# Weights and tables of all stages loaded ahead, and the closings of attention and delta groups reordered, in a chain of nineteen stages

## The chip, the cores and the metric

One core of a Trainium2 chip runs the whole program as one launch. The metric is the device time of that launch in microseconds. It was measured three times. One further execution was profiled, and every row below is from it; its times count from the start of its span.

## The reference, cut to what matters

A tensor x of 4 x 512 x 128 floats goes through eight blocks. Each ends with a residual sum and a layernorm:

```python
x = layernorm(x + causal_attention(rmsnorm(x)) @ wo)     # 8 heads of 64, gated
x = layernorm(x + top2_of_8_experts(x))
x = layernorm(x + full_attention(rmsnorm(x)) @ w_out)    # 16 heads of 64
x = layernorm(x + x2), x2 = two layers of windowed attention and gated gelu, each on a shifted x
x = layernorm(x + linear_attention(x))                   # 16 heads of 8, with rotation
x = layernorm(x + sigmoid(xr @ W_r) * (relu(xk @ W_k)**2 @ W_v))
x = layernorm(x + gated_delta_rule(x))                   # 8 heads of 128, conv of 4 taps
x = layernorm(x + one_of_32_experts(x))
```

All of it is in float32. Every block has weights of its own, and some have tables (cosines, masks, one matrix that spreads rows), which come from DRAM.

## The kernel before, in words

x stays in SBUF as x_tok, 128 tokens of a tile on the partitions, 16 tiles, in four groups of four tiles (B = 4 sequences of N = 512 tokens, T = 4 tiles). A second copy, xn_chan, has the channels on the partitions and is what the projections read. A residual join makes it: statistics (bn_stats, bn_aggr) and normalize on VectorE, the inverse root on GpSimd, four transposes on TensorE, an evacuation on ScalarE.

The program is nineteen stages, each one block with a program for each engine and a barrier at its end. In order: the first join (L80), causal attention (L499), two of eight experts (L871), full attention (L499), then twice local attention (L1619), a join, gated GELU (L2013), a join (the last one of these is sum3), linear attention (L1238), join sum4, token mix (L1525), join sum5, delta gates (L2119), delta rule (L2229), one of 32 experts (L1076). Before a stage does anything with its loads, SP clears the semaphores of the stage before (clear_spent, L74) and issues the loads; the engines wait for them. Buffers and semaphores of a stage are given back at its end.

The order inside a stage is written out by hand. Attention runs over pairs of heads (4 causal, 8 full), with 16 steps each, one step for a tile of 128 queries; position n has the scores, maxima and exponentials of step n, the transposes of step n-2, and the products with v from n = 6 on. NORM_AT = 10 is heads_out (L831), OUT_AT = 11 the output product (L713), ADD_AT = 12 the add to x_tok (L840). A loop over pairs on the chip covers the middle; positions 12 to 27 of the last pair are written out and have the calls of closing(n) behind them. The next pair's weights are loaded by SP in a loop at L598 to L600, after ScalarE has copied the output weights (L779, position 8); ScalarE takes them at position 12 (L772), in order with its exponentials:

```python
with sp.Fori(0, pairs - 1) as pair:
    sp.wait_ge(wo_ready, pair + 1)
    sp.dma_start(w_land[:], dram[weights][bass.ds(pair + 1, 1), :, :, :]).then_inc(w_loaded, 16)
```

The class Tail (L367) has the parts of the join that attention, experts and delta rule do at their own end: statistics, root, normalize, turn (the transposes, L466) and evacuate.

The delta rule runs over 8 heads times 4 sequences, with windows of three rounds at a time: new, mid and old. Two more windows follow without new work. Its loads are norm_w, four identities, w_in, w_conv, product, decay and w_out, in this order on SP. product and decay are read from rows that the delta gates stage wrote.

## Time and profile before

| | |
|---|---|
| time, median of 3 | 2808.94 us (2808.5 to 2812.31) |
| time of the profiled execution | 2812.86 us |
| its span | 2811.1 us, 45631 instructions |
| TensorE busy | 2419.9 us, 86% |
| VectorE, ScalarE, GpSimd busy | 58%, 43%, 25% |
| mean granted TensorE clock | 0.924 of full speed |
| DMA | 37.29 MB, 13 GB/s over the span |

Busy shares are averages over nineteen stages. The clock is what was granted to TensorE; it has two levels, 0.5 (1.2 GHz) and 1.0 (2.4 GHz). Idle time of an engine that nobody waits for costs nothing.

### The profile page before, as it was taken

How to read it: one execution, taken by the hardware profiler on the slowest of the kernel's cores; microseconds unless marked ns; L12 is line 12 of the kernel's file. 1: busy time of each engine (PE TensorE's matmuls, PEld its weight loads, DVE VectorE, ACT ScalarE, POOL GpSimd, SP SyncE). 2: the span in 40 equal slices, each digit the busy share in tenths (PEclk: the TensorE clock that was granted, in tenths of full speed). 3: DMA queues.
4: the chain of work that ended last, by engine and by line, in shares of the span. 5: the costliest groups of instructions: out<-in, count | busy, mean ns of one | idle time of the engine just before them, and what ended most of it. 6: DMA issues, size and time to landing. Idle time of an engine off the chain costs nothing. (4 is left out here: it accounts for less than half of the span.)

```text
span 2811.1 us, 45631 instructions
## 1 busy us (share of the span) xinstructions
PE 2419.9 (86%) x15017; PEld 1635.7 (58%) x15017; DVE 1626.7 (58%) x3341; ACT 1199.4 (43%) x3219; POOL 698.2 (25%) x640
## 2 busy tenths in 40 slices
PE   6998897999999968997699865459999999999867
PEld 3554564455555534554356544238888888888744
DVE  2555445555555546774477645546666676766524
ACT  4553222555555535553355424214444444444312
POOL 0001001000000017771477422112233233322200
PEclk9999898999999987997699977579999999999969
DMA  0000000000000000000000000010000000001000
GB/s 25 5 4 0 23 17 10 4 4 4 4 4 4 4 17 10 1 0 11 27 2 0 2 9 15 3 42 35 2 35 34 35 1 34 35 1 36 1 18 15
DMA packets 22691, 37.29 MB, mean 13 GB/s; under 512 B 5632, under 2 KB 15904, under 8 KB 20544
## 3 DMA queue, kind: packets, MB, share of 16 engines
q1 hardware_dynamic: 22592, 36.06, 3.9%
q8 instruction: 52, 0.85, 0.1%
q14 instruction: 47, 0.39, 0.0%
HBM read 34.61 MB, written 1.18 MB: 13 GB/s over the span
## 5 line engine op out<-in xcount | busy, mean ns | idle before, releaser
L846 DVE TENSOR_REDUCE full_neg_max<-psum 128x2 f32<-128x1024 f32 x128 | 156.7, 1224 | 96.3 <-PE psum L666 95.3
L2586 ACT COPY delta_defect<-psum 128x512 f32<-128x512 f32 x160 | 93.8, 586 | 263.5 <-PE psum L2448 263.5
L2448 PE MATMUL psum<-delta_system,delta_inverse 128*128 128x128 f32 x1280 | 176.1, 280 | 16.4 <-DVE delta_inverse L2727 12.8
L2459 PE MATMUL psum<-delta_inverse,delta_defect 128*128 128x128 f32 x1280 | 174.1, 279 | 16.5 <-ACT delta_defect L2586 16.5
L2459 PEld LDWEIGHTS psum<-delta_inverse,delta_defect 128*128 128x128 f32 x1280 | 157.7, 191 | 38.7 <-ACT delta_defect L2586 36.6
L794 ACT ACTIVATE full_probs<-psum,full_neg_max 128x512 f32<-128x512 f32 x256 | 174.4, 691 | 2.1 <-DVE full_neg_max L846 2.1
L2448 PEld LDWEIGHTS psum<-delta_system,delta_inverse 128*128 128x128 f32 x1280 | 155.3, 191 | 30.1 <-DVE delta_inverse L2727 29.6
L2727 DVE SCALAR_TENSOR_TENSOR delta_inverse<-delta_inverse,psum 128x512 f32<-128x512 f32 x160 | 109.1, 682 | 108.8 <-PE psum L2459 108.8
L680 PEld LDWEIGHTS psum<-identity,full_probs 128*128 128x128 f32 x1024 | 112.8, 141 | 95.5 <-issue 90.7
L2685 DVE SCALAR_TENSOR_TENSOR delta_kq<-psum,delta_w_conv,delta_kq 128x511 f32<-128x511 f32 (+2 forms) x192 | 142.7, 744 | 40.7 <-ACT delta_kq L2563 39.5
L851 DVE COPY full_probs_t<-psum 128x512 f32<-128x512 f32 x128 | 88.5, 691 | 129.1 <-PE psum L680 129.1
L622 POOL TENSOR_TENSOR full_coef_wide<-full_inverse,full_ones 128x512 f32<-128x512 f32 x32 | 33.4, 1044 | 475.1 <-DVE full_inverse L824 475.1
L787 ACT COPY full_probs_t<-psum 128x512 f32<-128x512 f32 x128 | 75.1, 587 | 172.4 <-PE psum L680 172.3
L666 PE MATMUL psum<-full_k_chan,full_q_chan 64*128 64x512 f32 x512 | 145.8, 647 | 1.0 <-ACT full_v_tok L766 0.7
L1799 PE MATMUL psum<-local_w_qkv,local_x_now 128*128 128x512 f32 x192 | 124.7, 736 | 24.9 <-DMA local_w_qkv<-in_w_qkv_local 15.8
L692 PE MATMUL psum<-full_probs_t,full_v_tok 128*64 128x512 f32 x512 | 139.6, 624 | 6.2 <-DVE full_heads_out_t L831 6.2
L680 PE MATMUL psum<-identity,full_probs 128*128 128x128 f32 x1024 | 139.0, 279 | 0.0
L2648 POOL TENSOR_TENSOR delta_kq_decayed<-delta_kq,delta_product 128x512 f32<-128x512 f32 x64 | 80.3, 1276 | 228.1 <-DVE delta_kq L2685 228.1
L1936 ACT ACTIVATE local_probs<-psum,local_neg_max 128x192 f32<-128x192 f32 (+1 forms) x256 | 102.5, 408 | 67.5 <-DVE local_neg_max L1978 67.5
L2402 PE MATMUL psum<-xn_chan,delta_w_in 128*128 128x512 f32 x192 | 104.2, 626 | 19.5 <-DMA delta_w_conv<-in_w_conv 12.6
L2641 POOL TENSOR_TENSOR delta_d_strict<-delta_d_t,delta_identities 128x512 f32<-128x512 f32 x32 | 40.6, 1269 | 309.2 <-DVE delta_d_t L2695 309.2
L1779 POOL TENSOR_TENSOR local_norm<-local_norm,local_power 128x16 f32<-128x16 f32 x32 | 93.2, 2912 | 51.7 <-DVE local_norm L1969 51.7
(407 smaller groups left out, 5695.8 us busy)
## 6 DMA issues: line engine op xcount, KB each, us to landing
delta_product<-decay_rows SPq DMA_DIRECT2D x8, 1024.0 KB, 5.2
delta_decay<-decay_rows SPq DMA_DIRECT2D x8, 1024.0 KB, 7.4
experts_w<-in_w_experts SPq DMA_DIRECT2D x8, 384.0 KB, 3.0
full_w_land<-in_w_attn SPq DMA_DIRECT2D x8, 256.0 KB, 2.7
delta_w_in<-in_w_in SPq DMA_DIRECT2D x8, 256.0 KB, 2.5
local_w_qkv<-in_w_qkv_local SPq DMA_DIRECT2D x2, 768.0 KB, 4.3
x_tok<-in_tokens SPq DMA_DIRECT2D x4, 256.0 KB, 2.8
causal_w_land<-in_w_attn SPq DMA_DIRECT2D x4, 256.0 KB, 2.7
```

What stands on the lines that cost most here:

```text
L666: tick = nc.tensor.matmul(banks[:, h, 0:width(s)], q_chan[rows, seq % 2, bass.ts(i, P)], k_chan[rows, seq % 2, 0:width(s)], start=True, st ...
L680: tick = nc.tensor.transpose(pt_banks[:, h, bass.ts(j, P)], probs[:, s % P_RING, h, bass.ts(j, P)], core.identity[:])
L692: tick = nc.tensor.matmul(pv_bank[h * E:(h + 1) * E, first:N], v_tok[:, seq % 4, j, h * E:(h + 1) * E], probs_t[:, seq % 2, h, j, first:N] ...
L794: nc.scalar.activation(probs[:, s % P_RING, h, 0:width(s)], score_banks[s % 2][:, h, 0:width(s)], ACT.Exp, bias=neg_max[:, s % STEPS, h:h ...
L846: nc.vector.tensor_reduce(neg_max[:, s % STEPS, :], score_banks[s % 2][:, :, 0:width(s)], AX_X, ALU.max, negate=True).then_inc(max_ready, 1)
L1799: nc.tensor.matmul(free_bank[:], x_now[:, bass.ts(tile % T, P)], w_qkv[:, which, :]).then_inc(raw_ready[which], 1)
L1936: tick = nc.scalar.activation(probs[:, s % P_RING, h, W + first:2 * P], both[:, h, first:KEYS], ACT.Exp, bias=neg_max[:, t, head:head + 1] ...
L2402: tick = nc.tensor.matmul(bank[:], w_in[:, which, :], core.xn_chan[:, bass.ts(b, N)])
L2448: tick = nc.tensor.matmul(defect_bank[:, bass.ts(t, P)], x[:, t, :], w[:, t, :])
L2459: tick = nc.tensor.matmul(r_bank[:, bass.ts(t, P)], defect[:, t, :], x[:, t, :])
L2685: nc.vector.scalar_tensor_tensor(out[:, back:N], in_bank[which][:, 0:N - back], w_conv[:, which, TAPS - 1 - back:TAPS - back], out[:, back:N],
L2727: tick = nc.vector.scalar_tensor_tensor(x, x, 2.0, by_tile(r_bank), ALU.mult, ALU.subtract)
```

## The change

Eleven bundles of weights and tables, and a twelfth for the causal attention, get places in SBUF of their own and semaphores that live for the whole program (class Ahead). The first join's SP program loads the causal bundle, between the tokens and its own column. The causal attention's SP program loads the other eleven, waits for each of them to land before it goes on to the next, and only then enters its loop over pairs. All other stages find the loads done. Of what a stage loads in a loop, only the first round is in the bundle: pair 0 of an attention, experts 0 and 1, head 0. The first waits of the local and the linear attention, which were split in two, are now one wait for all. In the delta rule the four identities now come from DRAM. product and decay are loaded as before.

In the closing of an attention, statistics and root of groups 0 to 2 go two positions later, their normalize from ADD_AT + 1 to ADD_AT + 4, and the turns and evacuations of groups 1 and 2 three later. Group 3 has statistics and normalize at position 24, behind the normalize of group 2. In the delta rule the windows with new work have no part of the join any more; statistics and root of groups 0 and 1 are in the window behind them, and the last window has the rest.

The bundles, in the order of loading, with the number of loads of each: eight (4), full (1), window0 (8), gated0 (3), window1 (8), gated1 (3), linear (10), mixing (4), gates (3), rule (8), many (8).

```diff
+class Ahead:
+    def __init__(self, core, name, shapes, loads):
+        self.name, self.loads = name, loads
+        self.places_stack = ExitStack()
+        self.place = {key: self.places_stack.enter_context(
+            core.nc.sbuf_tensor(f"{name}_{key}", shape, F32, side="right")) for key, shape in shapes.items()}
...
+    def load(self, sp):
+        for key, part, source, signal in self.loads:
+            place = self.place[key][:] if part is None else self.place[key][:, part, :]
+            sp.dma_start(place, source).then_inc(self.sem[signal], 16)
+    def landed(self, sp):
+        for signal, semaphore in self.sem.items():
+            sp.wait_ge(semaphore, self.count[signal])
...
 # join
+                for a in ahead:
+                    a.load(sp)
...
 # attention
+        LAST_ADD = ADD_AT + STEPS - T
...
-                sp.dma_start(w_land[:], dram[weights][0]).then_inc(w_loaded, 16)
-                if causal:
-                    sp.dma_start(mask_f[:], dram["causal_mask"]).then_inc(constants_loaded, 16)
-                if gates:
-                    sp.dma_start(w_gates[:], dram[gates]).then_inc(constants_loaded, 16)
+                for a in ahead:
+                    a.load(sp)
+                    a.landed(sp)
                 with sp.Fori(0, pairs - 1) as pair:
...
-                    for g in groups_at(n, ADD_AT):
-                        join_up.root(pool, g)
+                    for g in groups_at(n, ADD_AT + 2):
+                        if g < B - 1:
+                            join_up.root(pool, g)
+                    if n == LAST_ADD:
+                        join_up.root(pool, B - 1)
...
-                    if n == STEPS + 1:
-                        pe.wait_ge(probs_ready, 2 * STEPS * pairs)
-                        join_up.turn(pe, 0, tail_banks[0])
-                    for g in groups_at(n, ADD_AT + 2):
-                        if g:
+                    for g in groups_at(n, ADD_AT + T + 1):
+                        if g == 0:
+                            pe.wait_ge(probs_ready, 2 * STEPS * pairs)
+                        if g < B - 1:
                             join_up.turn(pe, g, tail_banks[g])
+                    if n == LAST_ADD + 2:
+                        join_up.turn(pe, B - 1, tail_banks[B - 1])
...
-                    for g in groups_at(n, ADD_AT):
-                        dve.wait_ge(added, B * (pairs - 1) + (g + 1))
-                        join_up.statistics(dve, g)
-                    for g in groups_at(n, ADD_AT + 1):
-                        join_up.normalize(dve, g)
+                    for g in groups_at(n, ADD_AT + 2):
+                        if g < B - 1:
+                            dve.wait_ge(added, B * (pairs - 1) + (g + 1))
+                            join_up.statistics(dve, g)
+                    if n == LAST_ADD:
+                        dve.wait_ge(added, B * pairs)
+                        join_up.statistics(dve, B - 1)
+                    for g in groups_at(n, ADD_AT + T):
+                        if g < B - 1:
+                            join_up.normalize(dve, g)
+                    if n == LAST_ADD:
+                        join_up.normalize(dve, B - 1)
...
 # two of eight
-                with sp.Fori(0, X // 2) as turn:
+                with sp.Fori(1, X // 2) as turn:
...
 # linear attention, PE
-                pe.wait_ge(first_loaded, 16 * FIRST)
+                pe.wait_ge(loaded, own.count["loaded"])
...
 # delta rule, SP
-                sp.dma_start(norm_w[:], dram["norm_w"].partition_broadcast(P)).then_inc(constants_loaded, 16)
-                sp.dma_start(identities[:, 0, :], core.identity[:]).then_inc(constants_loaded, 16)
-                for t in range(1, T):
-                    sp.dma_start(identities[:, t, :], core.identity[:]).then_inc(constants_loaded, 16)
...
-                    sp.dma_start(w_in[:], dram["w_in"][src, :, :, :]).then_inc(w_in_loaded, 16)
-                    sp.dma_start(w_conv[:], dram["w_conv"][src, :, :, :]).then_inc(w_in_loaded, 16)
+                    if not isinstance(head, int):
+                        sp.dma_start(w_in[:], dram["w_in"][src, :, :, :]).then_inc(w_in_loaded, 16)
+                        sp.dma_start(w_conv[:], dram["w_conv"][src, :, :, :]).then_inc(w_in_loaded, 16)
...
 # delta rule, DVE, window(new, mid, old)
                     if old: right_side(old, 3)
+                    if not new and not mid:
+                        join_up.normalize(dve, 0)
+                        dve.wait_ge(added, B * (H - 1) + 3)
+                        join_up.statistics(dve, 2)
+                        join_up.normalize(dve, 1)
...
                     if old: gate_out(old)
+                    if not new and not mid: join_up.normalize(dve, 2)
...
-                    for g in last_of(old):
-                        dve.wait_ge(added, B * (H - 1) + (g + 1))
-                        join_up.statistics(dve, g)
-                        if g:
-                            join_up.normalize(dve, g - 1)
+                    if not new:
+                        for g in (0, 1) if mid else (3,):
+                            dve.wait_ge(added, B * (H - 1) + (g + 1))
+                            join_up.statistics(dve, g)
...
 # build
+        later = [eight, full, *windowed[0], *windowed[1], linear, mix, gates, rule, many]
+        join(core, "first", load=True, add_branch=False, rms=(ALU.add, float(np.finfo(np.float32).eps)), scale="rms_w", ahead=[causal])
+        attention(core, "causal", "w_attn0", pairs=4, causal=True, gates="w_gates", own=causal, ahead=later)
+        causal.give_back()
```

## Rows read from the trace of the kernel before

**Rows 1.** The page: granted TensorE clock, in tenths, in 40 slices.

```profile
PEclk9999898999999987997699977579999999999969
```

**Rows 2.** Timeline, start of one_of_many: start us, us, engine, line, operation, idle before.

```profile
2680.98 0.59 ACT L485 COPY xn_chan<-psum 128x512 f32<-128x512 f32 x1 [1.07 <-PE psum L466]
...
2681.83 0.10 POOL L410 MEMSET experts_join_power<- 128x4 f32 x1 [3.28 <-POOLq L67]
...
2685.95 0.34 SPq L1121 DMA_DIRECT2D experts_w_router<-in_w_router  x1
...
2694.09 6.18 PE L1136 MATMUL psum<-experts_w_router,xn_chan 128*128 128x32 f32 x28 [13.15 <-DMA experts_spread_f<-in_spread]
```

**Rows 3.** Timeline, starts of causal and full attention, GELU, linear attention.

```profile
26.49 7.00 PE L636 MATMUL psum<-causal_w_gates,xn_chan 128*128 128x8 f32 x32 [5.66 <-DMA causal_w_gates<-in_w_gates]
...
488.04 0.51 ACT L772 COPY full_w_now<-full_w_land 128x384 f32<-128x384 f32 x1 [4.70 <-DMA full_w_land<-in_w_attn]
...
1318.21 2.07 PE L2051 MATMUL psum<-xn_chan,gelu_w 128*128 x2 [6.64 <-DMA gelu_b<-in_b_gelu]
...
1700.48 5.01 PE L1332 MATMUL psum<-linear_w_qkv,xn_chan 128*128 128x384 f32 x8 [6.25 <-DMA linear_b_qkv<-in_b_qkv]
```

**Rows 4.** Timeline, starts of local attention, token mix, delta rule.

```profile
1048.60 0.62 ACT L1925 COPY local_x_now<-xn_chan 128x512 f32<-128x512 f32 x1 [2.61 <-POOL local_probs L1764]
...
1052.94 2.08 PE L1799 MATMUL psum<-local_w_qkv,local_x_now 128*128 128x512 f32 x2 [8.15 <-DMA local_w_qkv<-in_w_qkv_local]
...
1056.65 0.26 DVE L2005 CAST local_mask<-local_mask_f 128x192 bf16<-128x192 f32 x1 [13.04 <-DMA local_w_out<-in_w_out_local]
...
1058.55 1.54 POOL L1744 TENSOR_TENSOR local_part<-local_k_raw,local_table 128x512 f32<-128x512 f32 x1 [9.98 <-ACT local_k_raw L1901]
...
1784.67 1.14 ACT L1583 COPY mix_x_now<-xn_chan 128x512 f32 x2
...
1788.05 0.69 DVE L1600 TENSOR_TENSOR mix_change<-mix_x_now 128x512 f32<-128x512 f32 x1 [4.94 <-DMA mix_mu<-in_mu]
...
1856.03 0.36 SPq L2372 DMA_DIRECT2D delta_decay<-decay_rows  x1
...
1864.51 1.23 DVE L2695 TENSOR_TENSOR_SCAN delta_d_t<-delta_decay,delta_identities 128x512 f32<-128x512 f32 x1 [17.07 <-DMA delta_decay<-decay_rows]
```

**Rows 5.** Timeline, ScalarE's first work in the first join.

```profile
12.20 0.31 ACT L298 ACTIVATE first_squares<-x_tok 128x128 f32<-128x128 f32 x1 [7.13 <-DMA first_column<-in_rms_w]
```

**Rows 6.** Timeline, causal attention's loads, ScalarE's pair 1 copy, first local load.

```profile
23.31 0.34 SPq L593 DMA_DIRECT2D causal_w_land<-in_w_attn  x1
...
67.77 107.42 SPq L600 DMA_DIRECT2D causal_w_land<-in_w_attn  x3
...
79.74 0.51 ACT L772 COPY causal_w_now<-causal_w_land 128x384 f32<-128x384 f32 x1
...
1048.54 0.34 SPq L1735 DMA_DIRECT2D local_w_qkv<-in_w_qkv_local  x1
```

**Rows 7.** DMA issues at 1048 to 1060 us: count, KB each, us to landing.

```profile
local_w_out<-in_w_out_local SPq DMA_DIRECT2D x1, 256.0 KB, 4.9
```

**Rows 8.** Timeline, closing positions of the causal attention.

```profile
247.65 1.76 DVE L451 TENSOR_SCALAR x_tok<-x_tok,causal_join_moments,causal_join_rstd 128x128 f32<-128x128 f32 x4 [0.26 <-POOL causal_join_rstd L431]
...
250.15 1.37 PE L692 MATMUL psum<-causal_probs_t,causal_v_tok 128*64 128x512 f32 x4 [2.37 <-DVE causal_heads_out_t L831]
...
251.45 2.08 PE L666 MATMUL psum<-causal_k_chan,causal_q_chan 64*128 64x512 f32 x4
...
274.30 1.11 DVE L451 TENSOR_SCALAR x_tok<-x_tok,causal_join_moments,causal_join_rstd 128x128 f32<-128x128 f32 x4 [1.54 <-POOL causal_join_rstd L431]
```

**Rows 9.** Timeline, VectorE in the last windows of the delta rule.

```profile
2613.74 0.69 DVE L2727 SCALAR_TENSOR_TENSOR delta_inverse<-delta_inverse,psum 128x512 f32<-128x512 f32 x1 [2.88 <-PE psum L2459]
...
2638.12 0.69 DVE L2727 SCALAR_TENSOR_TENSOR delta_inverse<-delta_inverse,psum 128x512 f32<-128x512 f32 x1 [2.89 <-PE psum L2459]
...
2660.00 1.08 DVE L451 TENSOR_SCALAR x_tok<-x_tok,delta_join_moments,delta_join_rstd 128x128 f32<-128x128 f32 x4
```

More of the change, by code:

```diff
@@ L496, in at_least, with attention @@
         engine.wait_ge(semaphore, value)
-def attention(core, name, weights, pairs, causal=False, gates=None, tail=None):
+def attention(core, name, weights, pairs, causal=False, gates=None, tail=None, own=None, ahead=()):
     nc, dram = core.nc, core.dram
@@ L894, in two_of_eight @@
         chosen, chosen2 = buf("chosen", [P, TILES, X]), buf("chosen2", [P, TILES, X])
-        w = [buf(f"w{u}", [P, 3, 2 * P]) for u in range(2)]
+        w = [own.place[f"w{u}"] for u in range(2)]
         gated, hidden = buf("gated", [P, 2, N]), buf("hidden", [P, 4, N])
@@ L1295, in _ @@
                 core.clear_spent(sp)
-                for n, (place, source, every_partition) in enumerate(loads):
-                    src = dram[source].partition_broadcast(P) if every_partition else dram[source]
-                    sp.dma_start(place, src).then_inc(first_loaded if n < FIRST else loaded, 16)
             @block.gpsimd
@@ L1554, in _ @@
                 core.clear_spent(sp)
-                for place, source in loads:
-                    sp.dma_start(place[:], dram[source]).then_inc(loaded, 16)
             @block.tensor
             def _(pe):
-                pe.wait_ge(loaded, 16 * len(loads))
+                pe.wait_ge(loaded, own.count["loaded"])
                 with pe.Fori(0, B // PLACES) as turn:
@@ L1733, in _ @@
                 core.clear_spent(sp)
-                for n, (place, source) in enumerate(loads):
-                    sp.dma_start(place, source).then_inc(loaded if n else w_loaded, 16)
             def rotate(engine, api, b, tile, which):
@@ L1855, in position @@
                     if n == 0:
-                        pe.wait_ge(loaded, 16 * (len(loads) - 1))
+                        pe.wait_ge(loaded, own.count["loaded"])
                         pe.wait_ge(mask_ready, 1)
@@ L2010, in _, with gated_gelu @@
                 run(dve, position)
-def gated_gelu(core, name, layer, plus=None):
+def gated_gelu(core, name, own, plus=None):
     nc, dram = core.nc, core.dram
@@ L2036, in _ @@
                 core.clear_spent(sp)
-                for place, source in loads:
-                    sp.dma_start(place, source).then_inc(loaded, 16)
             @block.tensor
             def _(pe):
-                pe.wait_ge(loaded, 16 * len(loads))
+                pe.wait_ge(loaded, own.count["loaded"])
                 give_credit(pe, y_ready)
@@ L2067, in _ @@
             def _(act):
-                act.wait_ge(loaded, 16 * len(loads))
+                act.wait_ge(loaded, own.count["loaded"])
                 with act.Fori(0, B // 2) as turn:
@@ L2079, in _ @@
             def _(dve):
-                dve.wait_ge(loaded, 16 * len(loads))
+                dve.wait_ge(loaded, own.count["loaded"])
                 give_credit(dve, y_copied)
@@ L2826, in build, with wide @@
         core = Core(nc, stack, dram)
-        join(core, "first", load=True, add_branch=False, rms=(ALU.add, float(np.finfo(np.float32).eps)), scale="rms_w")
-        attention(core, "causal", "w_attn0", pairs=4, causal=True, gates="w_gates")
+        def wide(n):
+            return dram[n].partition_broadcast(P)
+        many = Ahead(core, "many", dict(w_router=[P, 32], router_b=[P, 32], numbers=[P, 32], w1=[P, 8, P], b1=[P, 8],
+                                        w2=[P, 8, D], b2=[32, D], spread_f=[32, 8, P]),
+                     [(key, None, source, "loaded") for key, source in (
+                         ("w_router", dram["w_router"]), ("router_b", wide("router_b")), ("numbers", wide("numbers32")),
+                         ("w1", dram["w1_many"]), ("b1", dram["b1_many"]), ("w2", dram["w2_many"]),
+                         ("b2", dram["b2_many"]), ("spread_f", dram["spread"]))])
```

214 lines of the change are left out of this document (119 added, 95 removed).

## The prediction

> **What bounds the kernel now.** I read the page first. TensorE is busy 86% of the span (the table above), and its clock row stands at nine tenths or more in most slices, with dips in the others, which lie around the seams between stages [rows 1]. The chain that ended last reaches back only to the last stage, because the program is nineteen stages with a barrier between them, and nothing of one stage overlaps the next. So the span is a sum over stages, and what an edit is worth has to be read at each seam. I went through the timeline at every seam, then through the last positions of both attention stages and of the delta stage, and then through the load times.
>
> What the reader is to see at a seam: the last evacuation (2680.98 + 0.59 = 2681.57) is followed 0.26 us later by the first instruction of the next stage, on an engine that waits for no load (2681.83). TensorE, which waits for the load, starts at 2694.09. In between SP clears the last stage's semaphores (to 2685.95), issues eight loads and waits for the last [rows 2].
>
> **Starts of twelve stages.** With the weights there already, TensorE starts at the barrier. Its idle time before the start holds the last evacuation (0.59, plus 0.04) and the 0.26, in all 0.9, which stay. The last stage gains 13.15 - 0.9 = 12.2 [rows 2]. The same subtraction gives for the causal attention 4.7 (5.66, evacuation 0.69), and linear attention 5.2 (6.25, less 0.15 of memsets). Two more starts have the same pattern: two of eight experts at 290.86, idle 6.70, 5.8, and the delta gates at 1830.43, idle 5.84, 4.9. In the full attention the first instruction is ScalarE's weight copy, idle 4.70, of which 0.26 stays: 4.4. In the gated GELU the evacuation takes 0.78: 6.64 - 1.1 = 5.5, twice, as the second layer shows the same row 320 us later [rows 3].
>
> Four starts have something else late next [rows 4]. In the local attention ScalarE's copy of x waits for GpSimd's memset and ends at 1049.22, so TensorE moves only from 1052.94 to 1049.25, 3.7 us; GpSimd's first rotation (1058.55), which starts when k is copied, moves with it, and loses 0.3 of a later wait on VectorE: 4.0, and 3.8 in the second layer. VectorE's wait for its tables (to 1056.65) goes too, at most 6.3 us, but GpSimd's side is then the later one. In the token mix VectorE starts at 1788.05 and would then wait for the first half of the copy at 1784.67, done at 1785.24: 2.75. In the delta stage VectorE waits for the decay table, which is written by the stage before and can't be loaded ahead; it is issued at 1856.03 behind seven loads of which none is left, so it leaves about 4.1 us sooner, and lands in 7.4 to 8.4 us: 4.5. TensorE's own start there is not the bound.
>
> Sum of the twelve: 12.2 + 4.7 + 5.8 + 5.2 + 4.9 + 4.4 + 11.0 + 7.8 + 2.75 + 4.5 = 63.3. A dozen fewer semaphore clears ahead of the joins' own loads (4.1 us for some 70 in rows 2, so 0.06 each): 0.5. Bounds: 55, if a third of the small starts lose 2 us to another wait, and 69, if the local stages get VectorE's 6.3.
>
> **The first join** pays. Its column load stands behind three new issues (0.34 + 2 x 0.43, some 0.47 apart), and ScalarE starts nothing before it lands (12.20) [rows 5]. 1.4 us at the least, 2.5 if 320 KB ahead of it also slow it; I take 1.5.
>
> **The load of pair 1 in the causal attention** is the largest cost. SP now issues 60 loads in eleven bundles, waits after each bundle, and only then reaches the loop that loads the next pair's weights. Behind that wait is the load of w_land, behind it ScalarE's copy at 79.74, in order, and behind that all exponentials. First issue to landing of each bundle, from the same loads in their stages: last issue offset plus its landing time. Local: the last of eight issues, 3.2 after the first at 1048.54, and its landing, 4.9, give 8.1 [rows 6, 7], and 8.5 in the second layer; likewise experts of two 4.5, full 2.7, GELU 3.65 twice, linear 7.1, mix 3.2, gates 3.5, many 8.1; the delta bundle, seven issues 0.47 apart and 2.5 for the last, 5.8. Sum 58.8, and 0.07 for each restart: 59.5. The loads begin 1.5 us after the barrier (21.81 to 23.31) and pair 1's own takes 2.7: landed 63.7 us after the barrier. ScalarE wants it 79.74 - 21.81 - 4.7 = 53.2 us after [rows 3, 6]. So ScalarE stalls 10.5 us. Before, this load was issued at 67.77 and had 9 us to spare [rows 6], so that cover is gone. After such a gap TensorE runs at the lower level for a while: I add 2 us, from what a short gap costs below. Ends: 0, if bundles run 10 us faster with no other load beside them, and 22.
>
> The Trainium skill (DMA: Bandwidth & Descriptors, Anatomy of one DMA) fits a transfer on another issue path as 2.0 us plus bytes over 436 GB/s. An estimate by that page for eleven bundles and 8.9 MB is 42.5 us, and by it the stall would be nil. The local bundle, 1.8 MB, speaks against it: 8.1 us here against 6.1 by the page.
>
> **Closing of the attention stages.** Before, VectorE takes the statistics of group g right behind its add and normalizes one position later, ahead of the heads_out product that TensorE waits for. For group 0 the normalize runs 247.65 to 249.41, slowed by GpSimd beside it; TensorE's product waits 2.37 us and then runs slow: 1.37 for four, and 2.08 for the next scores against 1.13 before the gap. A second such wait, for group 1, is 4.1 us long. For group 2 VectorE waits 1.54 for GpSimd's root and then normalizes for 1.11, again ahead of heads_out [rows 8]. The change puts statistics behind heads_out, where VectorE waits for scores anyway, and the normalize two positions later, when the root is long ready. The heads_out product comes 1.9 us sooner for group 0 (1.76 and the wait before it), 2.5 for group 1 (a wait of 0.85 for the root and a normalize of 1.75), 2.7 for group 2: 7.1. The turn of group 1, 0.9 to 1.1 us, leaves a place where TensorE is the bound. The clock: two slow stretches of about 1.5 us loss each (matmuls of that stretch against the same shapes before), most of which go if the gap is under 1 us. 9.5 in all. Last position: group 3's root still ends the stage, group 2's normalize fits in its 1.5 us wait: 0. The full attention has the same three waits (its group 0 product comes 2.5 us late, at 1008.25): 9.5. Ends for both together: 8, if later waits take half, and 23.
>
> **Closing of the delta stage.** The same update of two windows in a row stands 24.4 us apart (2613.74, 2638.12) with the first statistics between them, and so it does in the windows before, which have none: TensorE holds them, and taking the statistics away gives 0 [rows 9]. In the window after, statistics of groups 0 and 1 stand where one statistics and one normalize did, ahead of the same right-hand side (2660.00 + 1.08): 1.24 for 1.0, so 0.25 lost. In the last window 3.4 us are added in a wait of 3.7. The end hangs on group 3's root as before. Between 0 and 1.5 lost: 0.25.
>
> **Sum.** -63.3 - 0.5 + 1.5 + 12.5 - 19 + 0.25 = -68.5. The profiled execution took 2812.9 (1.8 outside its span), 0.14% over the median of 2808.9. From the median: 2740.4; I say 2741.
>
> **Rivals.** (a) No stall: if the bundles end 10 us sooner, 2728. For it, some landings in rows of single bundles are short; against it, 49 gaps of 0.47 between issues take 23 us and the eleven last landings, 1.9 to 5.3 each, add 36.5. 11%. (b) The closings give half or less, because the scores and the exponentials take the place of the wait: 2751 to 2759. 13%. (c) Starts lost to code. A fetch that used to hide under the load wait becomes bare, at the price of the shortest landing here, 1.6 us, on eleven starts: 2759. Against it, GpSimd, ScalarE and VectorE start 0.26 us after a barrier in rows 2 to 4; TensorE itself never does in this trace, so it is open for that engine. 10%. The Trainium skill (Runtime: NRT & Kernel Launch, Instruction fetch mechanics) says that fetch runs ahead in order and that a taken branch out of its window stalls; these stages are straight code at their seams, so by the page this is nothing. (d) Slower than before: SP's queue serves the 60 loads one after another. With about 2.9 us each the chain is 174 us, the stall 125, and the result about 2855; the change turns into a loss once the chain passes 59.5 + 68.5 = 128 us. Against it, the local bundle's eight loads landed in 8.1 us where their landing times add up to 39. 3%. (e) The reordered closing holds up TensorE in some way that undoes most of the starts, or the change does not reach them: 2795 to 2812. 3%.
>
> **Chances.** The forecast 60%, with its own range 2732 to 2752. 8 in 10: 2723 to 2762. What this kernel can tell from no change is 0.2%, 5.6 us: faster 0.95, same 0.02, slower 0.03.
>
> **What would show it.** PE's first matmul within 0.5 us of each barrier; ScalarE's second w_now copy in the causal stage near 87 us with a wait for the w_land load of 8 to 12 us before it, and nothing like it in the full stage; the waits of L692's product under 1 us each; the delta stage's length down by 4 only. If that w_land wait is missing, or the closings keep their length, the steps on them are wrong.

## The result, and the profile after

The changed kernel takes 2735.98 us (median of 4 runs, 2732.44 to 2737.35); the kernel before, on the same chip, 2810.62 (4 runs, 2808.5 to 2814.65). The ratio is 0.9731, 95% interval 0.9714 to 0.9748: 74.6 us less. Forecast was 2741 with 2723 to 2762. The profiled execution took 2735.8, span 2734.0, 77.1 under the span of before.

As nothing of one stage overlaps the next, the difference is a sum over stages. The table has each stage's length in the two traces, from the first instruction behind one barrier to the first behind the next. In the kernel before, the first instruction of the gated GELU waits for its load, so this wait counts to the join ahead of it; the two stand together in one row.

| stage | before | after | difference | forecast |
|---|---|---|---|---|
| first join | 21.81 | 23.22 | +1.41 | +1.5 |
| causal attention | 263.23 | 259.38 | -3.85 | -4.7 + 12.5 - 9.5 = -1.7 |
| two of eight | 198.57 | 192.75 | -5.82 | -5.8 |
| full attention | 562.65 | 546.72 | -15.93 | -4.4 - 9.5 = -13.9 |
| local attention, twice | 489.95 | 481.79 | -8.16 | -7.8 |
| join + GELU, twice | 123.88 | 111.43 | -12.45 | -11.0 |
| linear attention | 73.23 | 69.81 | -3.42 | -5.2 |
| token mix | 27.84 | 24.79 | -3.05 | -2.75 |
| delta gates | 25.38 | 20.35 | -5.03 | -4.9 |
| delta rule | 830.88 | 825.05 | -5.83 | -4.5 + 0.25 |
| one of 32 | 129.27 | 114.79 | -14.48 | -12.2 |
| the other joins | 64.41 | 63.92 | -0.49 | -0.5 |

The timeline of the changed kernel at four seams (start us, us, engine, line, operation, idle before), which answers to [rows 2 to 4]:

```profile
23.26 6.97 PE L669 MATMUL psum<-past_w_gates,xn_chan 128*128 128x8 f32 x32 [1.02 <-PEq L67]
...
475.36 0.51 ACT L806 COPY full_w_now<-all_pairs_w_land 128x384 f32<-128x384 f32 x1 [0.28 <-PEq L67]
...
1650.12 5.46 PE L1355 MATMUL psum<-lin_w_qkv,xn_chan 128*128 128x384 f32 x8 [1.18 <-POOL linear_v L1326]
...
2619.21 0.10 POOL L440 MEMSET experts_join_power<- 128x4 f32 x1 [2.83 <-POOLq L67]
...
2619.25 5.94 PE L1168 MATMUL psum<-many_w_router,xn_chan 128*128 128x32 f32 x27 [0.93 <-PEq L67]
```

TensorE's idle time in these rows is 0.9 to 1.2 us; it ends with the barrier, in the linear attention with GpSimd's memsets. In [rows 2 and 3] it was 5.66 to 13.15 and ended with a load. In the last stage TensorE starts 0.04 us behind GpSimd (2619.25 for 2619.21). It starts as early behind the first engine in the causal, the two of eight and the gates stages, 0.29 us behind it in the gated GELU, and 0.30 and 0.40 in the linear attention and the delta rule, where it waits for memsets: no fetch of code has come to light where the load wait was.

The same view of the causal stage, which answers to [rows 6]: the first and the last issue of the bundles, the load for pair 1, ScalarE's copy of it, and TensorE behind the copy.

```profile
24.73 0.33 SPq L98 DMA_DIRECT2D eight_w_gate<-in_w_gate  x1
...
82.06 0.41 SPq L98 DMA_DIRECT2D many_spread_f<-in_spread  x1
...
87.14 0.37 SPq L630 DMA_DIRECT2D past_w_land<-in_w_attn  x1
89.77 0.51 ACT L806 COPY causal_w_now<-past_w_land 128x384 f32<-128x384 f32 x1 [13.66 <-DMA past_w_land<-in_w_attn]
...
90.81 1.94 PE L713 MATMUL psum<-identity,causal_probs 128*128 128x128 f32 x8 [11.79 <-ACT causal_probs_t L821]
```

SP is 62.4 us on its way from the first bundle to pair 1. The copy that started 57.93 us after the barrier now starts 66.55 after it, with 13.66 us of waiting for w_land before it; TensorE is idle 11.79 and then takes 1.94 for eight transposes that took 1.04 before. The full stage, whose loop has no bundles ahead of it, shows nothing of the kind: its pair periods are 65.69 us in both traces.

And its closing, which answers to [rows 8]:

```profile
265.45 1.11 DVE L481 TENSOR_SCALAR x_tok<-x_tok,causal_join_moments,causal_join_rstd 128x128 f32<-128x128 f32 x4
...
267.18 0.64 DVE L865 TENSOR_TENSOR causal_heads_out_t<-psum,causal_coef_t 128x512 f32<-128x512 f32 x1
...
267.96 1.73 PE L725 MATMUL psum<-causal_probs_t,causal_v_tok 128*64 128x512 f32 x8 [0.64 <-DVE causal_heads_out_t L865]
```

The normalize (here of group 0) takes 1.11 us, not 1.75, as no wide product of GpSimd runs beside it, and it ends 0.6 before the heads_out of group 1 starts. TensorE waits 0.64 us for group 1. In the kernel before it was:

```profile
264.20 1.77 PE L692 MATMUL psum<-causal_probs_t,causal_v_tok 128*64 128x512 f32 x4 [4.13 <-DVE causal_heads_out_t L831]
```

From the last pair's w_now copy to the barrier the causal stage takes 83.9 us for 97.1 (198.72 to 282.60; 187.93 to 285.04), the full stage 101.1 for 112.9.

### The profile page after: what moved, and what is told of

Its sections match the earlier page's. It is cut to its first block and busy times, and to the rows that moved or that the text cites. A ratio compares the mean times of both kernels' runs of the same rounds, so it can differ in the third digit from the quotient of the medians.

```text
span 2734.0 us, 45604 instructions
## 1 busy us (share of the span) xinstructions
PE 2408.2 (88%) x15017; PEld 1628.7 (60%) x15017; DVE 1624.3 (59%) x3341; ACT 1197.8 (44%) x3219; POOL 694.4 (25%) x640
## 5 line engine op out<-in xcount | busy, mean ns | idle before, releaser
L713 PEld LDWEIGHTS psum<-identity,full_probs 128*128 128x128 f32 x1024 | 112.1, 140 | 94.9 <-issue 89.3
L2686 DVE SCALAR_TENSOR_TENSOR delta_kq<-psum,rule_w_conv,delta_kq 128x511 f32<-128x511 f32 (+2 forms) x192 | 142.9, 745 | 41.7 <-ACT delta_kq L2563 40.5
L1809 PE MATMUL psum<-window_w_qkv,local_x_now 128*128 128x512 f32 x192 | 122.2, 722 | 19.1 <-ACT local_x_now L1935 11.8
L2641 POOL TENSOR_TENSOR delta_d_strict<-delta_d_t,rule_identities 128x512 f32<-128x512 f32 x32 | 40.6, 1269 | 313.6 <-DVE delta_d_t L2696 313.6
L2402 PE MATMUL psum<-xn_chan,rule_w_in 128*128 128x512 f32 x192 | 104.2, 626 | 13.8 <-DVE delta_kq L2686 7.6
```

The costliest lines, as they stand in the source:

```text
L713: tick = nc.tensor.transpose(pt_banks[:, h, bass.ts(j, P)], probs[:, s % P_RING, h, bass.ts(j, P)], core.identity[:])
L1809: nc.tensor.matmul(free_bank[:], x_now[:, bass.ts(tile % T, P)], w_qkv[:, which, :]).then_inc(raw_ready[which], 1)
L2402: tick = nc.tensor.matmul(bank[:], w_in[:, which, :], core.xn_chan[:, bass.ts(b, N)])
L2686: nc.vector.scalar_tensor_tensor(out[:, back:N], in_bank[which][:, 0:N - back], w_conv[:, which, TAPS - 1 - back:TAPS - back], out[:, back:N],
```

## The stall in the causal stage: is it SP's order?

**Pair loop first.**

```diff
 core.clear_spent(sp)
 join_up.load(sp)
-for a in ahead:
-    a.load(sp); a.landed(sp)
 with sp.Fori(0, pairs - 1) as pair:
     sp.wait_ge(wo_ready, pair + 1)
     sp.dma_start(w_land[:], dram[weights][pair + 1]) ...
+for a in ahead:
+    a.load(sp); a.landed(sp)
```

> The changed kernel, with SP's loop that loads the weights of pairs 1 to 3 of the causal attention put ahead of the eleven bundles. Theory (the 13.7 us for which ScalarE waits ahead of its second w_now copy come from SP's order alone): the copy goes back to about 53.2 us after the barrier, the stage loses the 8.6 us by which that copy came later than before plus the 4.7 of its start, 13.3, and 0.8 of low clock in the pair after it, in all 14: 2722 us, ratio to before 0.9685. Rival (the 8.9 MB disturb the engines wherever they are loaded): they then move into pairs 2 and 3, whose copies stand 54.1 us apart; if the pairs become longer by what the stall was, the time stays at 2730 to 2736. Rival (SP gets to the end of its bundles later than the stage ends, as it starts them some 155 us into the stage): the bundles take 62 us, the stage has 30 more than that, so 0 is expected of it, and a longer stage if it is wrong.

Measured: 2720.92 us (2718.67 to 2722.03), ratio 0.9677 (0.966 to 0.9693), 15 us under the changed kernel. Its timeline:

```profile
63.19 0.35 SPq L627 DMA_DIRECT2D past_w_land<-in_w_attn  x1
...
75.14 0.51 ACT L806 COPY causal_w_now<-past_w_land 128x384 f32<-128x384 f32 x1
...
170.81 0.34 SPq L98 DMA_DIRECT2D eight_w_gate<-in_w_gate  x1
...
227.02 0.41 SPq L98 DMA_DIRECT2D many_spread_f<-in_spread  x1
```

The copy has no wait before it and starts 52.16 us after the barrier (22.98). The pair loop is done at 170.8, the bundles follow up to 227, and the stage ends at 268.3. It is 245.28 us long for 259.38. From a pair's w_now copy (L806) to its copy of the output weights (L813) it takes 40.57 us in pair 2, with no load beside it, and 40.57 in pair 3, with the bundles beside it:

```profile
129.23 0.51 ACT L806 COPY causal_w_now<-past_w_land 128x384 f32<-128x384 f32 x1
...
169.80 0.29 ACT L813 COPY causal_w_now<-past_w_land 128x128 f32<-128x128 f32 x1
...
183.32 0.51 ACT L806 COPY causal_w_now<-past_w_land 128x384 f32<-128x384 f32 x1
...
223.89 0.29 ACT L813 COPY causal_w_now<-past_w_land 128x128 f32<-128x128 f32 x1
```

So 8.9 MB next to the products cost the engines nothing that shows. The stall is SP's order alone. It held the copy back by 14.4 us (66.55 for 52.16), and the stage is 14.1 longer by it. The clock hides 1.1 us in this comparison: from the last pair's copy to the barrier the changed kernel takes 83.9 us and this one 84.9, and the other kernels of this study with the new closing take one or the other.

**The waits between bundles.**

```diff
 for a in ahead:
     a.load(sp)
+for a in ahead:
     a.landed(sp)
```

> The changed kernel, with all eleven bundles issued back to back and the eleven waits for their landing behind them, still ahead of the pair loop. Theory (the chain is long through the last landings of each bundle, which SP waits for one by one): 60 issues, 0.47 apart, are out 28 us after the first; if the 8.9 MB go at the rate of the local bundle (1.8 MB in some 8 us) they have landed by 40 us, and pair 1's load lands 21 us sooner than in the changed kernel, ahead of the 13.7 us that ScalarE waits: no stall, 2722 us as with the pair loop first. Rival (one load after another, whatever SP does): the chain stays at 62 us and the time at 2736. Between the two, if the queue takes only so many open loads: SP's issues spread, stall 0 to 13.

Measured: 2720.6 us (2719.41 to 2720.89), ratio 0.9677 (0.9661 to 0.9693), the same as with the pair loop first. The causal stage is 243.8 us long. Its timeline:

```profile
24.39 0.33 SPq L98 DMA_DIRECT2D eight_w_gate<-in_w_gate  x1
...
54.48 0.41 SPq L98 DMA_DIRECT2D many_spread_f<-in_spread  x1
...
62.71 0.37 SPq L631 DMA_DIRECT2D past_w_land<-in_w_attn  x1
...
74.66 0.51 ACT L807 COPY causal_w_now<-past_w_land 128x384 f32<-128x384 f32 x1
```

60 issues are out in 30.5 us, so at 0.51 each, and SP reaches the pair loop in time: pair 1's load leaves at 62.71, where ScalarE has just given w_land free. Half of the chain of 62.4 us is issue, the other half waits for landings that nobody needs there. Either edit alone takes the whole stall away.

**A longer chain.**

```diff
 def load(self, sp):
     for key, part, source, signal in self.loads:
         sp.dma_start(place, source).then_inc(self.sem[signal], 16)
+        done[signal] = done.get(signal, 0) + 16
+        sp.wait_ge(self.sem[signal], done[signal])
```

> The changed kernel (bundles ahead of the pair loop), where SP waits for the landing of each of the loads of the eleven bundles before it issues the next. Theory (what the change costs in the causal stage is the length of SP's chain past the 53 us at which ScalarE wants pair 1's weights, microsecond for microsecond): some 50 loads at about 2.9 us make a chain of 150 to 175 instead of 62, the stall grows by 90 to 110, the time is 2825 to 2850: slower than before, the prediction's rival (d) as a kernel. Rival (single loads land faster when alone, 2.0 us): 110 to 120, 2790. If the time does not follow the chain, the stall has another cause.

Measured: 2813.54 us (2812.0 to 2816.87, 10 runs), ratio 1.0008 (0.9999 to 1.0017). Its timeline:

```profile
24.38 0.33 SPq L104 DMA_DIRECT2D eight_w_gate<-in_w_gate  x1
...
164.42 0.37 SPq L637 DMA_DIRECT2D past_w_land<-in_w_attn  x1
166.98 0.51 ACT L813 COPY causal_w_now<-past_w_land 128x384 f32<-128x384 f32 x1 [92.11 <-DMA past_w_land<-in_w_attn]
```

The chain is 140.04 us for 62.41, 77.6 more. ScalarE's copy comes 77.6 later behind the barrier, the stage is 77.1 longer (336.5 for 259.4), and the median time is 77.6 more, known to some 5 us. The size that I expected was too large (2.33 us a load, not 2.9), and the kernel came out even with the one before, not slower. The rule holds between these two chains: past the point at which ScalarE wants the weights, SP's chain is the stage's time, one for one. At 140 us it eats the whole gain of the change; the prediction had that point at 128. The Trainium skill (DMA: Bandwidth & Descriptors, Anatomy of one DMA) has 2.0 us plus bytes over 436 GB/s for one transfer on another issue path, and for the 256 KB of a w_land an estimate by it is 2.6 us. The trace agrees there (2.56 from issue at 164.42 to the copy at 166.98). For 4 KB the estimate is 2.0 us, and the trace has values on both sides of it: 1.57 us from the issue of the gate weights to the next issue, 2.50 from that of the experts' numbers.

## The closings

**Alone, in the kernel before.** Statistics, root, normalize, turn and evacuation of both attention stages as in the change; no load ahead.

> The kernel before, with the closings of both attention stages reordered as in the change, and nothing loaded ahead (the delta closing as before). By the two traces, from the last pair's w_now copy to the barrier: causal 97.1 to 83.9, full 112.9 to 101.1, so 13.2 and 11.8 less, 25.0: 2785.6 us, ratio 0.9911. Rival (the prediction's size, 9.5 each): 2791.6, ratio 0.9932. Rival (part of the 25 belongs to the loads ahead, by way of the clock): less than 20 here, and the rest is missing in neither kernel alone.

Measured: 2784.64 us (2781.0 to 2787.7), ratio 0.9901 (0.9885 to 0.9918), 26 us less. By stage: causal 250.05 for 263.23, full 551.25 for 562.65, together 24.6. This is the estimate of the two traces (25.0), and the rival by which part of it belongs to the loads is out.

**Undone, in the changed kernel.**

> The changed kernel with the old closings of both attention stages (statistics right behind the add, normalize one position later). If the two parts of the change add up: 2736 + 25 = 2761 us, ratio 0.9823. Rival (prediction's size of the closings): 2755. If this kernel and the one with the closings alone don't add up to the change (ratios below 1 of 0.0177 and 0.0089, together 0.0269), the stages share something, the clock first of all.

Measured: 2758.86 us (2758.34 to 2759.58), ratio 0.9813 (0.9797 to 0.983), 22.9 more than the changed kernel. By stage: full 558.28 for 546.72, causal 271.08 for 259.38, though here ScalarE's wait for pair 1 was 15.06 us. The two parts of the change add up within their intervals (0.0099 + 0.0187 = 0.0286 against 0.0269, each known to some 0.0017). The closings are worth 23 to 26 us, not the 19 of the prediction and not its rival's half. In the changed kernel 1.1 of this is the clock's (83.9 us for the last pair of the causal stage, not 84.9).

**Half of the reordering.** Pair loop first; the statistics and the root stand right behind the add again, the normalize and what follows stay late.

```diff
-for g in groups_at(n, ADD_AT + 2):        # statistics; POOL's root likewise
-    if g < B - 1: ...
-if n == LAST_ADD: ...
+for g in groups_at(n, ADD_AT):
     dve.wait_ge(added, B * (pairs - 1) + (g + 1))
     join_up.statistics(dve, g)
 for g in groups_at(n, ADD_AT + T): ...    # normalize stays late
```

> Pair loop first, and of the reordered closings of attention only one half: VectorE's normalize (and with it the turn and the evacuation) stands where the change puts it, but the statistics and GpSimd's root stand right behind the add again. Theory of the prediction (the normalize ahead of the heads_out product, with its wait for the root, is what TensorE loses): nearly all of the 24 us of both stages is kept, since the statistics (1.24 us) fall into waits for scores: 2721 to 2723 us. Rival (the root on GpSimd ahead of the wide coefficients, and the statistics ahead of the maxima, hold up the scores as much): 10 to 12 of the 24 are lost, 2731 to 2733.

Measured: 2727.31 us (2724.66 to 2730.7), ratio 0.9703 (0.9688 to 0.9718), 6.4 over the kernel with the pair loop first; by stage causal 248.22 for 245.28, full 548.92 for 546.83. Its timeline for group 0:

```profile
243.81 0.64 DVE L862 TENSOR_TENSOR causal_heads_out_t<-psum,causal_coef_t 128x512 f32<-128x512 f32 x1
...
244.59 1.08 PE L722 MATMUL psum<-causal_probs_t,causal_v_tok 128*64 128x512 f32 x4 [0.30 <-ACT causal_probs_t L818]
...
252.94 1.08 DVE L481 TENSOR_SCALAR x_tok<-x_tok,causal_join_moments,causal_join_rstd 128x128 f32<-128x128 f32 x4
...
254.17 0.63 PE L496 MATMUL psum<-identity,x_tok 128*128 128x128 f32 x4 [1.83 <-DVE x_tok L481]
```

Of the 2.37 us wait in [rows 8] 0.30 is left, by the place of the normalize alone. What the late statistics and roots add is seen at the next group: with statistics (1.24) and normalize (1.08) in a row ahead of it, the turn waits 1.83 us. The kernel with the pair loop first has them apart:

```profile
251.30 0.63 PE L496 MATMUL psum<-identity,x_tok 128*128 128x128 f32 x4 [0.65 <-DVE x_tok L481]
```

So four fifths come from the place of the normalize, as the prediction's step on them said, and 5 us from that of the statistics and the root, which moved together here and which the prediction put at nothing. The 5 us are those of this hybrid, in which early statistics meet a late normalize; in the old order that pairing does not exist. Group 0 has no other group beside it: counted from the last pair's w_now copy, its heads_out stands at 61.40 us before, 59.38 here and 58.74 with the pair loop first, so 2.0 us are the normalize's and 0.6 the statistics' and the root's; in the full stage (74.08, 72.11, 72.11) all 2.0 are the normalize's.

**The delta stage.** Pair loop first, old delta closing; a single run, 2722.2 us.

> Pair loop first, with the delta stage's old closing (statistics of one group and normalize of the one before in each of the last windows). The prediction had the new closing at 0.25 us lost; the two traces have 43.71 us before and 43.40 after from the last but one window's update to the barrier, 0.3 gained. This kernel should show 43.7 in the trace, with the right-hand side of the second last window 0.17 us sooner and the end 0.45 later; the time can't tell it.

The update two windows from the end, the right-hand side of VectorE in question, and the transposes of group 3 ahead of the barrier (at 2604.06), old closing:

```profile
2560.36 0.69 DVE L2731 SCALAR_TENSOR_TENSOR delta_inverse<-delta_inverse,psum 128x512 f32<-128x512 f32 x1 [2.89 <-PE psum L2463]
...
2583.24 0.28 DVE L2739 TENSOR_TENSOR delta_w_rhs<-delta_v_tok,psum 128x128 f32<-128x128 f32 x1
...
2602.06 1.11 PE L496 MATMUL psum<-identity,x_tok 128*128 128x128 f32 x4 [0.54 <-DVE x_tok L481]
```

and with the new closing (barrier at 2603.95):

```profile
2560.56 0.69 DVE L2728 SCALAR_TENSOR_TENSOR delta_inverse<-delta_inverse,psum 128x512 f32<-128x512 f32 x1 [2.89 <-PE psum L2459]
...
2583.61 0.26 DVE L2736 TENSOR_TENSOR delta_w_rhs<-delta_v_tok,psum 128x128 f32<-128x128 f32 x1
...
2602.40 0.66 PE L496 MATMUL psum<-identity,x_tok 128*128 128x128 f32 x4 [2.19 <-DVE x_tok L481]
```

From the update to the right-hand side 22.88 us against 23.05, as forecast 0.2 lost; from there to the end 20.82 against 20.34, 0.5 gained. The end hangs on group 3's root in both, as forecast. The gain lies behind it: the last four transposes take 0.66 us for 1.11, at a granted clock of 0.84 for 0.50 in the last 5 us. Whether the clock rose there because the transposes of group 2 now run earlier is not shown. 43.70 against 43.39 in all: the step was off in sign, by 0.6 us, by a clock that it did not count.

## The starts, and the clock behind them

**The last stage loads its own bundle again.** Pair loop first.

```diff
 core.clear_spent(sp)
+own.load(sp)            # in one_of_many; the bundle taken out of the eleven
```

> Pair loop first, and the bundle of the last stage (one of 32 experts) loaded by that stage itself behind its semaphore clears, as before. Prediction's term for this start: 12.2 us. By the two traces the stage has become 14.5 shorter, of which 12.25 stand at VectorE's first instruction and 2.2 behind it, where TensorE's clock is granted at another time. If the 2.2 belong to the start, the stage here is 129.3 long and the time 2735.3; if they are chance, 127.0 and 2733.1.

Measured: 2735.14 us (2732.64 to 2736.3), ratio 0.9727 (0.9714 to 0.974), against 0.9677: 14 us. By stage 127.64 for 114.85, so the start is worth 12.8 with the clock behind it (12.0 of this stands at VectorE's first instruction, 19.16 for 7.16 us into the stage). The stage before the change was 129.27 long; 1.6 us of the 14.5 are the clock's chance, and two kernels of this study whose last stage is the changed one to the letter had 116.4 instead of 114.8. The time alone, known to some 6 us, would fit the other reading as well, by which all 14.5 belong to the start.

**Keeping TensorE busy in its first gap.** Pair loop first.

```diff
 tick.then_inc(logits_ready, 1)
+for _ in range(16):
+    nc.tensor.matmul(core.banks[0][:, 0:P], core.identity[:], core.identity[:])
 pe.wait_ge(onehot_ready, 1)
```

> Pair loop first, and in the last stage TensorE runs 16 products of the identity with itself into a free bank right behind the router's product, where it otherwise idles some 6.6 us for VectorE (the result is not used). Theory (the stage's slow stretches, the bias products and the first three expert products at 2.07 us instead of 1.12, come from the lower clock after that gap): at 0.28 us each the filler takes 4.5 us and fits the gap, the clock is granted sooner or doesn't fall back, and the stage loses 3 to 5 us: 2717. Rival (the clock's phase has nothing to do with this gap): same, 2721. Rival on the other side (the filler at the lower clock runs into the transposes): up to 1 us longer.

Measured: 2718.58 us (2715.32 to 2719.88), ratio 0.9666 (0.9653 to 0.9679); by stage 112.11 for 114.85. The windows of 5 us from the barrier, each with its length, the busy us (and instructions) of TensorE, its weight loads, VectorE, ScalarE and GpSimd, the granted clock, and the DMA share and GB/s, with the pair loop first alone:

```profile
2603.95:2608.95 5.00, 4.96 (x24) 4.99 (x24) 0.00 (x0) 1.04 (x1) 0.10 (x1) 0.50 0.00 0
2608.95:2613.95 5.00, 2.05 (x10) 1.91 (x9) 2.81 (x25) 0.00 (x0) 0.00 (x0) 0.50 0.00 0
2613.95:2618.95 5.00, 1.97 (x10) 1.37 (x11) 3.63 (x29) 0.00 (x0) 0.00 (x0) 0.50 0.00 0
2618.95:2623.95 5.00, 5.00 (x38) 4.25 (x37) 3.21 (x4) 1.57 (x3) 0.00 (x0) 0.83 0.00 0
2623.95:2628.95 5.00, 4.03 (x9) 1.45 (x8) 0.56 (x1) 1.46 (x3) 0.00 (x0) 0.51 0.00 0
2628.95:2633.95 5.00, 5.00 (x7) 1.20 (x6) 1.29 (x3) 1.37 (x2) 0.00 (x0) 0.50 0.00 0
```

and with the filler, from the second window on:

```profile
2608.89:2613.89 5.00, 5.00 (x25) 5.00 (x25) 2.81 (x25) 0.00 (x0) 0.00 (x0) 0.51 0.00 0
2613.89:2618.89 5.00, 4.09 (x36) 3.52 (x36) 4.23 (x30) 0.00 (x0) 0.00 (x0) 1.00 0.00 0
2618.89:2623.89 5.00, 4.03 (x33) 3.83 (x34) 2.38 (x3) 2.34 (x4) 0.00 (x0) 1.00 0.00 0
2623.89:2628.89 5.00, 5.00 (x8) 0.99 (x6) 1.14 (x2) 1.37 (x2) 0.00 (x0) 0.66 0.01 3
2628.89:2633.89 5.00, 5.00 (x12) 1.55 (x12) 2.30 (x4) 2.74 (x4) 0.00 (x0) 1.00 0.00 0
```

With TensorE idle for 6 us the clock stays at the lower of its two levels (0.50, 1.2 GHz) until 15 us into the stage and is back there at 20 to 30; with the gap filled it is at the upper level (2.4 GHz) from 10 us on, but for a short fall at 20 to 25. The products behind the gap gain by that (the first 16 take 1.92 us for 3.59; the third of the experts' first products 1.12 for 2.08), and where the second products of the experts start the stage is 4.4 us ahead, of which these lose 1.6 again (9.04 us for 7.41). The filler itself costs nothing: the product that ends the gap starts 13.03 us into the stage without it and 13.04 with it, since VectorE sets it. The time tells little, as its interval overlaps the other's; the stage does: 112.1 and, in the kernel with everything together, 111.9, where no kernel without the filler is under 114.8.

**The column load of the first join.** Pair loop first, and the column issued ahead of the causal bundle.

> Pair loop first, and in the first join the column load issued ahead of the three loads for the causal attention. Theory (ScalarE starts 1.42 us later in the changed kernel, 13.62 for 12.20, because three issues stand ahead of the load it waits for, and the stage has become 1.41 longer for that alone): the first join goes back to 21.8, the time to 2719.4, ratio 0.0005 under that of the kernel with the pair loop first. Rival (320 KB beside it slow the column as well): the three loads now follow it, so that goes too, no difference. Rival (the causal bundle, issued 0.5 later, lands after the barrier): no, it has 9 us. The time can hardly tell 1.4 us; the start of ScalarE in the trace can.

Measured: 2720.14 us (2718.28 to 2723.43), ratio 0.9675 (0.9662 to 0.9688): the time doesn't tell it. The trace does: ScalarE starts at 11.93 and the stage is 21.53 us long, 1.45 less. That the three issues ahead of the column were the whole of the cost, and not their 320 KB, is seen in the traces before and after: the column was issued 1.51 us later (11.24 for 9.73) and landed no slower (2.36 us for 2.45).

**All of it together.** Pair loop first, the filler, and the column issued right behind the first group of x and the identity.

```diff
 if g == 0:
     sp.dma_start(core.identity[:], dram["identity"]) ...
+    for i, source in enumerate(columns):
+        sp.dma_start(column[:, i:i + 1], source) ...
```

> Pair loop first, the 16 filling products in the last stage, and in the first join the column load issued second, right behind the first group of x and the identity, where it stood behind all four groups of x. Theory (ScalarE, and with it the whole first join, waits at 11.9 to 13.6 us for the column alone; the first group of x has landed at 3.7): ScalarE starts at 5.0, behind its table load, then follows the x loads, of which the last lands at about 11.5; squares, root, operand, transposes and evacuation of the last group take 5.3 us more: barrier at 17 instead of 21.5 to 23.0, and with the filler's 2.7 the time is 2720.9 - 5.5 - 2.7 = 2712.7, ratio 0.9650. Rival (the x loads, 1.9 us apart, are what the join waits for in truth): barrier at 20 or later, 2716.

Measured: 2711.75 us (2710.88 to 2714.11), ratio 0.9645 (0.9632 to 0.9658): 99 us under the kernel before (2811.2 in these runs) and 24 under the changed one. ScalarE's first work, and the barrier behind the first join, answer to [rows 5]:

```profile
3.80 1.28 ACT L330 ACT_TABLE_LOAD   x1 [3.80 <-DMA x_tok<-in_tokens]
5.09 0.31 ACT L330 ACTIVATE first_squares<-x_tok 128x128 f32<-128x128 f32 x1
...
17.79 0.10 POOL L442 MEMSET causal_join_power<- 128x4 f32 x1 [3.06 <-POOLq L67]
```

5.09 for 12.20: in the kernel before, too, the first join waited for 512 bytes that stood behind 1 MB of x. The stage is 17.8 us long where 17 was expected, 5.2 less than with the pair loop first.

## Why the prediction was right, and where not

**The views and the sum.** Reading each seam, and costing each start by TensorE's idle time less what stays, held: two of eight 5.82 for 5.8, gates 5.03 for 4.9, mix 3.05 for 2.75, GELU 6.2 for 5.5, local 4.61 and 3.55 for 4.0 and 3.8. The starts together gave 67.9 for 63.3. More came from the last stage (2.3; VectorE's first instruction came 12.25 sooner, as forecast, and the rest is the clock behind it), from both GELU seams (1.4, of which 1.3 in the joins ahead of them: TensorE starts 0.7 and 0.6 sooner there, as SP has fewer semaphores to clear before their load), from the causal start (1.1, as a copy without a wait stands 52.2 us after the barrier, not 53.2), from the delta rule (1.0, as the decay table landed in 6.7 us instead of 8.4, with one other load in its stage's start where there were nine; that this is the reason is not shown), and from local attention, mix and gates (0.8 together). Linear attention gave 1.8 less than its 5.2; kernels of this study with the same linear stage were 67.1 to 67.4 or 69.3 to 69.8 long, so the missing microseconds are the clock's phase, not the start.

**The stall.** The mechanism and its place were as forecast, and this was the term on which the sign of the causal stage hung. Its length was under-sized: ScalarE waited 13.66 us, above the 8 to 12 that were named as its sign. The chain was 62.4 for 59.5 (the eight-experts bundle 6.0 for 4.5, the second local one 9.8 for 8.5), and ScalarE wanted the weights 52.2 us after the barrier where 53.2 stood. That makes a stall of 14.4 for 10.5; the clock behind it took 0.8 for 2 (pair 1 is 54.86 us long for 54.10). Together 15.2 where 12.5 stood; the 14.1 of the kernel with the pair loop first are these less the 1.1 of clock in the last position. Rival (a), no stall, is out in this kernel, and is what two one-line edits make of it; their 2720.9 and 2720.6 lie below the 2728 that it gave, as the closings and starts gave more.

**The closings.** This is the step that was mis-sized: 19 forecast, 25.0 in the traces, 23 to 26 in the runs. Read between the same instructions of both traces in the causal stage, the product behind heads_out came sooner by 2.66, 2.80 and 2.82 us for groups 0 to 2, where 1.9, 2.5 and 2.7 stood, 1.2 more; the slow stretches behind the waits and the turn's place gave 3.9 where 2.4 stood; the last position gave 1.1 where 0 stood, which is the clock (it is 9.7 us long in the kernel with the pair loop first, as it was before). The place of the statistics and the root, costed at nothing as they fall into waits, was worth 2 to 3 us in each stage in the hybrid above; the cost of the normalize for group 0, 1.9 by the prediction, was 2.0. Rival (b), half or less, is refuted by both kernels on it.

**The small ones.** The first join cost 1.41 for 1.5. The delta closing gained 0.3 where 0.25 lost stood: the window that got longer lost the 0.2, and the last four transposes, which ran at the higher clock, gave 0.5.

**Rival (c)**, a fetch of code in each start, is out: TensorE starts 0.04 us behind the first engine in four of the stages and at most 0.40 behind it in the gated GELU, the linear attention and the delta rule, where 1.6 a start stood. The Trainium skill (Runtime: NRT & Kernel Launch, Instruction fetch mechanics) has the fetch run ahead in order in straight code; the trace agrees. **Rival (d)**, loads one after another whatever SP does, is out in this kernel, and its price of one for one was measured: 77.1 us of the stage for 77.6 of chain. **Rival (e)** has nothing left.

So the errors on the terms were -4.6 (starts), +2.7 (stall), -6.0 (closings) and -0.7 (delta closing and first join), 8.6 on a sum of 68.5. At the median 4.4 of it are seen: the profiled execution of before was 2.2 above its own median of four, and the forecast started from 2808.9 where that median is 2810.6. That these errors ran against each other, the stall against the closings and the starts, and the starting point against the rest, is luck; the time is closer to the forecast than the terms are.

## What to carry to other kernels

Weights loaded ahead of their stage are worth the whole bare load wait of each start, here 68 us over twelve, but the queue that issues them is in order: whatever stands behind them on it, above all a loop that feeds the stage at hand, pays for the chain one for one from the point where its consumer comes due, as it did here. Put the far-off loads behind the near ones, and wait for landings once. In a pipelined order written out by hand, look at what the engine does ahead of the one product that TensorE waits for; moving a normalize by three positions, with its transposes and evacuation, was worth some 10 us a stage.

## What the runs showed of the hardware that I had not expected

- Stages that are the same in all kernels with the change have two or three lengths, by where the granted clock turns: local attention 240.1 to 242.8, join and GELU 54.4 to 56.9, linear attention 67.1 to 69.8 us. They trade with each other, and the times of one kernel agree within 0.3% all the same. A microsecond or two of a stage's difference is no evidence of an edit there.
- 16 products that nobody reads, in a 6 us gap, made the stage 2.7 us shorter through the clock.
- 60 loads, 8.9 MB, moved beside the attention without a trace in its pace (40.57 us of a pair with and without).
- A load waited for by itself takes 2.33 us on average from issue to next issue; in the eleven bundles, each waited for as a whole, 1.04; issued back to back, 0.51.
